# Attention and recurrent gates on one core: the keys centred by means, slab 0 in whole halves, the orders of five engines redone

**Profile.** How to read it: one execution, slowest core, us unless ns; L and a number is a source line. 1 busy time by engine, 2 the same in 40 slices (tenths; PEclk the granted TensorE clock), 3 DMA queues, 4 the chain that set the end, 5 groups by cost and what they waited for, 6 DMA issues and landing times.

```text
span 103.6 us, 1890 instructions
## 1 busy us (share of the span) xinstructions
PE 97.7 (94%) x620; PEld 86.4 (83%) x620; DVE 74.6 (72%) x194; ACT 49.8 (48%) x107; POOL 33.6 (32%) x60
## 2 busy tenths in 40 slices
PE   6999999989999999999999999999999999999930
PEld 6999896979997789887888888999988888899920
DVE  0455598999999989996841899999923014798980
ACT  0516997336288970177316932643204163721630
POOL 5005329539881069670600007005000040000540
PEclk9999999999999999999999999999999999999997
DMA  2999999900000000000000000000200002400066
GB/s 33 276 366 427 403 399 387 331 32 0 9 0 3 0 0 0 0 0 6 0 0 0 0 0 0 3 0 6 101 0 0 0 0 82 171 6 28 23 206 199
DMA packets 5465, 9.06 MB, mean 87 GB/s; under 512 B 464, under 2 KB 3408, under 8 KB 5456
## 3 DMA queue, kind: packets, MB, share of 16 engines
q1 hardware_dynamic: 4448, 6.77, 18.3%
q10 hardware_dynamic: 1008, 2.18, 5.9%
HBM read 6.85 MB, written 2.10 MB: 86 GB/s over the span
## 4 chain that ended last, share of the span: by engine, by line
PE 71%; DMA 10%; DVE 9%; SPq 2%; POOL 2%; issue 1%; ACT 1%; DVEq 0%; POOLq 0%; ACTq 0%
PE p_ring L1068 33%; PE p_ring L1120 11%; DMA XX<-xx 10%; PE p_ring L1147 9%; PE p_ring L1129 5%; PE p_slab L1046 4%; PE p_scores L993 2%; PE p_slab L1035 1%; PE p_slab L1036 1%; DVE X L782 1%; DVE st L679 1%; PE p_slab L1171 1%; PE p_scores L1171 1%; DVE st L617 1%; PE p_probsT L1011 1%
## 5 line engine op out<-in xcount | busy, mean ns | idle before, releaser
L457 ACT ACTIVATE gate<-p_ring,bias 128x512 f32<-128x512 f32 x24 | 16.4, 691 | 27.7 <-PE p_ring L1129 21.0
L1068 PE MATMUL p_ring<-HT_hi,W_lo 128*128 128x512 f32 (+1 forms) x56 | 15.7, 364 | 0.0
L1068 PE MATMUL p_ring<-HT_hi,W_hi 128*128 128x512 f32 (+1 forms) x56 | 15.7, 369 | 0.0
L1068 PE MATMUL p_ring<-HT_lo,W_hi 128*128 128x512 f32 (+1 forms) x56 | 14.8, 363 | 0.0
L1068 PEld LDWEIGHTS p_ring<-HT_hi,W_lo 128*128 128x128 f32 x56 | 9.8, 188 | 1.7
L1068 PEld LDWEIGHTS p_ring<-HT_lo,W_hi 128*128 128x128 f32 x56 | 9.6, 188 | 1.4
L1068 PEld LDWEIGHTS p_ring<-HT_hi,W_hi 128*128 128x128 f32 x56 | 9.1, 189 | 1.3 <-issue 0.2
L717 DVE SCALAR_TENSOR_TENSOR add<-gate 128x512 f32<-128x512 f32 x8 | 5.5, 687 | 5.4 <-ACT gate L457 5.4
L340 POOL TENSOR_TENSOR U_lo<-U,U_hi 128x256 fp32r<-128x256 f32 x8 | 6.2, 803 | 9.4 <-ACT U_hi L487 6.2
L737 DVE SCALAR_TENSOR_TENSOR C_lo<-C,C_hi 128x512 fp32r<-128x512 f32 x8 | 5.4, 683 | 4.2 <-ACT C_hi L466 4.2
L360 POOL TENSOR_TENSOR XX<-head,XX 128x512 f32<-128x512 f32 x2 | 2.6, 1296 | 17.8 <-ACT head L472 17.8
(11 more groups left out here) (146 smaller groups left out, 228.1 us busy)
## 6 DMA issues: line engine op xcount, KB each, us to landing
X<-x SPq DMA_DIRECT2D x2, 512.0 KB, 10.2
XX<-xT SPq DMA_DIRECT2D x2, 512.0 KB, 6.9
out<-XX SPq DMA_DIRECT2D x3, 256.0 KB, 2.2
out<-X SPq DMA_DIRECT2D x3, 256.0 KB, 2.2
XX<-xx ACTq DMA_DIRECT2D x2, 256.0 KB, 6.4
XX<-xx SPq DMA_DIRECT2D x2, 256.0 KB, 6.1
XX<-xx SPq DMA_DIRECT2D x1, 512.0 KB, 10.3
XX<-xx ACTq DMA_DIRECT2D x1, 512.0 KB, 10.4
```

Of the source, the lines that this page charges most:

```text
L457: nc.scalar.activation(gate[:, q, oc], p_ring[n % RING][:], ACT.Tanh, bias=bias[:, c:c + 1], scale=1.0 if q == 2 else 0.5).then_inc(s_act, 1)
L1068: last = mm(bank[:, half(h)], w[:, k, q, oc * P:(oc + 1) * P], ht[:, STEPS * g + t, k, half(h)], start=(start and k == 0), stop=(stop and ...
```

**Old kernel.**

- median of 3 runs: 104.78 us (104.63 to 105.25)
- profiled execution: 105.29 us, span 103.6 us
- granted clock of TensorE, mean: 0.994
- TensorE matmul busy: 97.7 us (94%)
- VectorE busy: 74.6 us (72%)
- ScalarE busy: 49.8 us (48%)
- GpSimd busy: 33.6 us (32%)
- chain that ended last: PE 71%, DMA 10%, DVE 9%, SPq 2%, POOL 2%

**Task.**

```python
xn = layernorm(x)
T = einsum('bqh,oh->bqo', ctx, W) + b                 # keys and values
x = x + relu((softmax(xn @ T^T) @ ctx) @ W.T + b)
# softmax(..) @ ctx @ W.T + b equals softmax(..) @ T, as the probabilities sum to 1
xn = layernorm(x)
c = in_c
for t in range(2):
    f, i = sigmoid(xn[t] @ wf.T + c @ uf.T + bf), sigmoid(xn[t] @ wi.T + c @ ui.T + bi)
    c = f * c + i * tanh(xn[t] @ wc.T + c @ uc.T + bc)
x = x + tanh(xn @ wo.T + c @ uo.T + bo)
```

**Patch.** The mean over the features of T is no longer taken out by centring W before a second set of matmuls. The column means of W (already at hand in `w_mean`) are multiplied with the context in one matmul per half, with every output row alike; ScalarE copies the result, and VectorE forms `Tc_T` from the plain product, the centred bias and this mean in one instruction. The matmul for the mean of the bias has one column in place of 80. Slab 0 comes in two transfers, each with the rows and the transposed x of one half, on two queues, in place of four. The last output piece is summed, passed through tanh and added in two halves of 128 columns. The orders of the calls on GpSimd, ScalarE, VectorE and TensorE are redone; the places at the start are shown here.

```diff
-            for h in range(2):
-                sp.dma_start(XX[:, 0, h, 0], xx[:, 0, h, 0]).then_inc(l_x[0, h], 16)
+            sp.dma_start(XX[:, 0, 0], xx[:, 0, 0]).then_inc(l_x[0, 0], 16)
...
-            for h in range(2):
-                act.dma_start(XX[:, 0, h, 1], xx[:, 0, h, 1]).then_inc(l_xT[f"0_{h}"], 16)
+            act.dma_start(XX[:, 0, 1], xx[:, 0, 1]).then_inc(l_x[0, 1], 16)
...
-            def tc_copy(oc):
-
-                act.wait_ge(s_tcps, oc + 1)
-                act.wait_ge(s_bc, 1)
-                nc.scalar.add(Tc_T[:, oc], p_tc[oc][:, 0:STEPS * KEYS], b_c[:, oc:oc + 1]).then_inc(s_tc, 1)
+            def t_mean():
+
+                act.wait_ge(s_tmps, 1)
+                nc.scalar.copy(T_mean[:], p_tmean[:, 0:STEPS * KEYS]).then_inc(s_tmean, 1)
...
+            t_mean()
             t_copy(1)
             t_copy(0)
-            tc_copy(1)
+            exponentials(0, 0)
+            u_hi(0)
             t_rows_copy()
-            u_hi(0)
-            exponentials(0, 0)
-            t_hi()
+            exponentials(0, 1)
             probs_T_copy(0, 0, 2)
-            exponentials(0, 1)
+            u_hi(1)
             w_hi(0)
             w_hi(1)
             probs_T_copy(0, 2, TILES)
             exponentials(1, 0)
             exponentials(1, 1)
+            t_hi()
             h_hi(0, 0)
...
             def output(g, j, t=None):
 
+                if (g, t) == (1, 1):
+                    for i, c in enumerate(parts(g, t)):
+                        dve.wait_ge(s_tanh, halves(g, j, t) + i)
+                        x1 = x_steps(g, j, t, t + 1)[:, 0, c]
+                        nc.vector.tensor_tensor(x1, head[:, j, t, c], x1, ALU.add).then_inc(s_y[1], 1)
+                    return
...
-            def w_centered(k):
-
-                dve.wait_ge(s_wmean, k + 1)
-                nc.vector.tensor_scalar(W_c[:, k], CW[:, k, 0:D], w_mean[:, k, 0:1], None,
-                                        ALU.subtract).then_inc(s_wc, 1)
...
             def tc_copy(oc):
 
-                dve.wait_ge(s_tcps, oc + 1)
                 dve.wait_ge(s_bc, 1)
-                nc.vector.tensor_scalar(Tc_T[:, oc], p_tc[oc][:, 0:STEPS * KEYS], b_c[:, oc:oc + 1], None,
-                                        ALU.add).then_inc(s_tc, 1)
+                dve.wait_ge(s_tps, oc + 1)
+                dve.wait_ge(s_tmean, 1)
+                nc.vector.scalar_tensor_tensor(Tc_T[:, oc], p_t[oc][:, 0:STEPS * KEYS], b_c[:, oc:oc + 1],
+                                               T_mean[:], ALU.add, ALU.subtract).then_inc(s_tc, 1)
...
             stats1(1, 0)
             stats1(1, 1)
-            t_lo()
+            score_max(1)
             reciprocal(0, 2, TILES)
             normalise(0, 2, TILES)
-            score_max(1)
+            residual(0, 0)
             max_scaled(1)
-            residual(0, 0)
+            stats1(2, 0)
             stats2(0, 0)
             residual(0, 1)
             reciprocal(1)
             stats2(0, 1)
-            normalise_again(1)
             layernorm(0, 0)
             layernorm(0, 1)
             normalise(1)
+            normalise_again(1)
+            stats1(2, 1)
+            h_lo(0, 0)
             layernorm(0, 2)
             layernorm(0, 3)
+            t_lo()
...
-            def tc_transposed(k):
-
-                pe.wait_ge(s_wc, k + 1)
-                t_transposed(W_c, k, p_tc, s_tcps)
+            def keys_mean(k):
+
+                pe.wait_ge(l_cw[k], 16)
+                pe.wait_ge(s_wmean, k + 1)
+                last = mm(p_tmean[:, 0:STEPS * KEYS], w_mean[:, k, 0:1].to_broadcast([P, P]), CW[:, k, D:],
+                          start=(k == 0), stop=(k == KC - 1))
+                if k == KC - 1:
+                    last.then_inc(s_tmps, 1)
...
-            keep_warm(35, p_ring[0])
+            keep_warm(28, p_ring[0])
+            bias_mean()
+            keys_mean(0)
             t_transposed(CW, 0, p_t, s_tps)
-            keep_warm(1, p_ring[0])
-            bias_mean()
+            keys_mean(1)
             t_transposed(CW, 1, p_t, s_tps)
-            tc_transposed(0)
-            tc_transposed(1)
-            fill(3, p_rows, s_bc, 1)
-            t_rows()
+            keep_warm(3, p_slab[1])
             scores(0, 0, 2)
-            fill(2, p_uc0, s_bc, 1)
             scores(0, 2, TILES)
...
             scores(2)
-            fill(1, p_rows, s_trc, 1)
             h_turn(0, 0)
+            fill(2, p_rows, s_trc)
             probs_turn(1)
-            h_turn(0, 1)
+            fill(1, p_rows, s_trc)
             gate_h(0, 0, 0, 0)
             gate_h(0, 0, 2, 0)
-            gate_h(0, 0, 1, 0)
+            gate_h(0, 0, 3, 0)
             gate_l(0, 0, 0, 0)
             gate_wlo(0, 0, 0, 0)
-            gate_l(0, 0, 1, 0)
-            gate_h(0, 0, 0, 1)
...
+            gate_l(0, 0, 3, 0)
+            h_turn(0, 1)
```

More of the change, by code:

```diff
@@ L168, in build @@
         l_x = {(s, h): sem(f"l_x{s}_{h}") for s, h in ((0, 0), (0, 1), (1, 0), (1, 1), (2, 0), (3, 0))}
-        l_xT = {n: sem(f"l_xT{n}") for n in ("0_0", "0_1", 2, 3)}
+        l_xT = {n: sem(f"l_xT{n}") for n in (2, 3)}
         stored = [sem(f"stored{j}") for j in range(TILES)]
@@ L372, in _ @@
             w_lo(0, 0)
-            t_mixed()
+            w_lo(0, 1)
             deviation2(0, 0)
             deviation2(0, 1)
-            w_head_lo(0)
-            w_lo(0, 1)
             w_lo(0, 2)
             w_lo(1, 0)
+            deviation1(2)
+            t_mixed()
+            u_lo(1, 0)
             w_lo(1, 1)
-            deviation1(2)
             w_lo(1, 2)
             deviation2(1, 0)
+            u_lo(0, 1)
             deviation2(1, 1)
-            u_lo(1, 0)
-            u_lo(0, 1)
+            deviation1(3)
             u_lo(1, 1)
+            w_head_lo(0)
             u_lo(0, 2)
@@ L468, in head_tanh @@
             def head_tanh(g, j, t=None):
+                if (g, t) == (1, 1):
+                    for i, c in enumerate(parts(g, t)):
+                        act.wait_ge(s_pre, halves(g, j, t) + i)
+                        nc.scalar.activation(head[:, j, t, c], head[:, j, t, c], ACT.Tanh).then_inc(s_tanh, 1)
+                    return
                 a, b = (0, STEPS) if t is None else (t, t + 1)
@@ L540, in _ @@
             exponentials(1, 1)
+            t_hi()
             h_hi(0, 0)
-            w_head_hi()
+            probs_T_copy(1)
             h_hi(0, 1)
-            probs_T_copy(1)
             probs_hi_again(1)
+            exponentials(2, 0)
+            exponentials(2, 1)
             gate_tanh(0, 0, 0)
@@ L548, in _ @@
             gate_tanh(0, 0, 2)
-            exponentials(2, 0)
-            exponentials(2, 1)
-            gate_tanh(0, 0, 3)
             h_hi(1, 0)
             h_hi(1, 1)
+            gate_tanh(0, 0, 3)
+            w_head_hi()
+            probs_T_copy(2)
             gate_tanh(0, 0, 4)
-            probs_T_copy(2)
             gate_tanh(0, 0, 5)
             probs_hi_again(2)
-            u_hi(1)
             c_hi(0, 0, 0)
             c_hi(0, 0, 1)
[L561 to L565, removed]
             exponentials(3, 0)
             exponentials(3, 1)
+            gate_tanh(0, 1, 0)
+            gate_tanh(0, 1, 1)
+            h_hi(2, 0)
+            h_hi(2, 1)
+            gate_tanh(0, 1, 2)
+            probs_T_copy(3)
+            gate_tanh(0, 1, 3)
             u_head_hi()
-            gate_tanh(0, 1, 3)
             gate_tanh(0, 1, 4)
-            c_hi(0, 1, 0)
             gate_tanh(0, 1, 5)
-            probs_T_copy(3)
             probs_hi_again(3)
@@ L774, in last_sum @@
                 bank = p_ring[n % RING] if t == 0 else p_last
-                nc.vector.tensor_tensor(head[:, TILES - 1, t], bank[:, 0:D], c_head[:], ALU.add).then_inc(s_pre, 1)
+                for c in parts(g, t):
+                    nc.vector.tensor_tensor(head[:, TILES - 1, t, c], bank[:, c], c_head[:, c], ALU.add).then_inc(s_pre, 1)
             def output(g, j, t=None):
+                if (g, t) == (1, 1):
+                    for i, c in enumerate(parts(g, t)):
+                        dve.wait_ge(s_tanh, halves(g, j, t) + i)
+                        x1 = x_steps(g, j, t, t + 1)[:, 0, c]
+                        nc.vector.tensor_tensor(x1, head[:, j, t, c], x1, ALU.add).then_inc(s_y[1], 1)
+                    return
                 a, b = (0, STEPS) if t is None else (t, t + 1)
@@ L892, in _ @@
             state_add(0, 0, 1)
-            bias_later()
+            score_max(3)
             state_sum(0, 0, 1)
             residual(2, 0)
+            c_lo(0, 0, 0)
+            stats2(2, 0)
             residual(2, 1)
-            stats1(3, 0)
-            stats2(2, 0)
-            c_lo(0, 0, 0)
             c_lo(0, 0, 1)
+            max_scaled(3)
             stats2(2, 1)
@@ L903, in _ @@
             layernorm(2, 1)
-            stats1(3, 1)
+            reciprocal(3)
             layernorm(2, 2)
-            score_max(3)
+            layernorm(2, 3)
```

(132 more changed lines are left out.)

110 lines of the change are left out of this document (52 added, 58 removed).

**Forecast.** The prediction took TensorE to bound the kernel after about 23 us, until about 95.7 us. It summed 104.78 - 0.3 (DMA) - 0.3 (overlap at the start) + 0.7 (work and stall behind the start) = 104.9 us, between 103.4 and 106.2.

**After the run.** The kernel now needs 2.3% more time.

| | before | after | after, measured a second time |
|---|---|---|---|
| median | 104.70 us (4 runs) | 107.25 us (4 runs) | 106.86 us (6 runs; before beside it 105.00 us, 17 runs) |
| ratio to before, 95% interval | | 1.0233 (1.0174 to 1.0292) | 1.0158 (1.0106 to 1.0210) |
| profiled execution, span | 105.29 us, 103.6 us | 107.34 us, 105.6 us | 106.18 us, 104.5 us |

The change made the kernel slower by 1.6 to 2.3%. The medians are of all executions; the ratios leave out those that ran over 1.5% longer than the fastest of their kernel, here one of 110.59 us and one of 110.44 us. The page of the kernel after: span, busy time, and the 40 slices of TensorE and VectorE.

A forecast was written before the change was run, and what follows sets the result against it.

The forecast's parts named there:

- the likeliest case within 1%: Whole kernel: time within 1% of before, chance 0.42; faster by over 1% 0.30, slower by over 1% 0.28.
- TensorE is full from 23 us on, so only the start, the end and new waits count: After about 23 us TensorE bounds the kernel until about 95.7 us; gains only before the first gate pass or after the last matmul.
- work and stall added behind the start: After the first gate pass: H's second transpose (0.63 us) and its low half waiting for more statistics, 0.7 us in all.
- The centred keys about 1 us sooner: At the start: two weight passes off VectorE and two matmuls off TensorE make keys about 1 us sooner; little survives.
- Slab 0 lands 0.5 us behind its first half, slab 1 0.3 us sooner: Input DMA: slab 0 whole some 0.5 us after its earlier first half; larger transfers may bring slab 1 0.3 us forward.
- VectorE's stretch up to the layer norm comes out even: VectorE before the layer norm at 20.77 us: T_two's 0.69 us leaves, slab 2 statistics of 0.75 us enter; even.
- A gain of 0.6 us at the start: Before the first gate pass: 0.3 us from the DMA and 0.3 us from overlap at the start.
- The end in two halves: 0: Last tanh in two halves pays a fixed cost twice and overlaps more: net 0.
- The rival named, early keys at 103.5 us: Early keys bring first attention, residual and layer norm 1.3 us forward, TensorE staying full: 103.5 us; faster by over 1%: 0.30.

**Why the prediction was wrong.**

The prediction was 104.9 us (103.4 to 106.2), with the likeliest case within 1%; the measurement was 107.25 us, and 106.86 us when taken again.

**The main cause.** The redone orders let TensorE wait behind its first gate pass, where it had hardly waited before. From the first gate pass to the last matmul it needed 75.84 us before and 78.16 us after, 2.32 us more. Four new waits make 2.24 us of it: 1.07 us ahead of the attention of slab 1, 0.41, 0.57 and 0.19 us ahead of transposes of H (the layer norm's result). The second transpose of H for slab 0, which now stands behind the first gate pass, adds 0.44 us (4 starts 0.11 us apart); the rest, about -0.4 us, is smaller waits and a slightly quicker spacing of the matmuls. Two moves, of VectorE's first biases and of GpSimd's deviations, and nothing else edited, brought the stretch to 76.88 us, 1.28 less, and the median from 107.25 to 105.28 us, ratio to before 1.0023 (0.9978 to 1.0068). What the median fell beyond 1.28 us is not shown to be the work of the moves: the changed kernel itself gave 106.86 us when measured again. With the orders of before put back behind the new start the stretch was 76.58 us, but the kernel took 107.27 us, as the first gate pass then came at 24.49 us, behind an H that GpSimd's operations had held.

**The largest wait**, 1.07 us, came for the most part from an operation of 4 columns. `bias`, the halved gate biases that VectorE makes ahead of the low part of the probabilities, took 0.17 us before and 1.31 us after, because GpSimd was adding `T_one`, the part of T that the attention multiplies by (25.27 to 26.57 us), and VectorE's operation ended only 0.03 us behind it. With the biases put ahead of the low part of T it took 0.17 us again, the low part of the probabilities came 1.33 us sooner, TensorE's wait fell to 0.34 us, which now ended with `T_one` itself, and the time was 106.60 us. `T_one` stands that late for two reasons, both read from the traces. On the new way to the keys the uncentred copy of T waits for the centred one and its transpose for the scores, so T's rows were copied at 13.24 us in place of 9.37. Then the redone lists of ScalarE and GpSimd put it further back: its inputs were done at 20.42 us (13.25 before), and two low parts of W and a deviation still stood ahead of it on GpSimd, so that it started at 25.27 us in place of 17.36. With the orders of before behind the new start it ran at 22.30 us and held the layer norm's H; no run put it where nothing hangs on VectorE. The Trainium skill, "SBUF — State Buffer", section "Who interferes with whom", says that the two engines share a pair of ports, and that when an operation of one has it, an operation of the other that needs it is blocked until it ends. The ends 0.03 us apart agree, and so does the run with the biases moved. It does not hold for every operation of GpSimd: in that run `bias` took its 0.17 us inside the power operation of a deviation.

**Step by step.**

- *TensorE is full from 23 us on, so only the start, the end and new waits count.* Right, and here stands the step that failed: work and stall added behind the start were put at 0.7 us and measured 2.32 us. The 0.7 us counted a moved transpose and a low half of H behind more statistics; it held nothing for VectorE's operations being held by GpSimd's, nor for what stands ahead of a deviation (the layer norm's scale, a power operation) on GpSimd's list. The wait of 0.41 us shows how such delays add up: with the biases alone moved it was gone, though the low part of U still stood between the two deviations, and with the deviations alone moved 0.32 us of it was left.
- *The centred keys about 1 us sooner.* They were done at 9.28 us in one execution and at 7.50 us in another, 8.85 before. What decides is when TensorE's clock rises: with the new start they were done at 7.34 to 7.66 us where it rose by 5.15 us (four profiles) and at 8.99 to 9.28 us where it rose at 8.35 us or later (five). Before, it rose at 6.66 us, so like is not compared with like.
- *Slab 0 lands 0.5 us behind its first half, slab 1 0.3 us sooner.* Slab 0 landed whole at 7.06 and 7.38 us on its two queues, 0.3 us behind the first halves of before (6.77 and 7.11) and 1.2 us ahead of the second ones (8.41 and 8.58). Slab 1 landed at 11.76 and 11.93 us in place of 12.94 and 13.11, so 1.2 us sooner, where 0.3 us was said. In the profiled execution VectorE took it up only at 13.23 us, as the keys had held its list.
- *VectorE's stretch up to the layer norm comes out even.* It did: 20.54 us against 20.77.
- *A gain of 0.6 us at the start.* Measured 0.31 us with a late rise of the clock, and 1.50 us with an early one, in the same kernel, both against the one profile of before. Part of either is the second transpose of H, which now stands behind that point and is paid for there.
- *The end in two halves: 0.* Right: 4.64 us from the last matmul's start, 4.62 before.

So the first gate pass did come sooner, by how much hangs on the clock, and 2.3 us of new waiting and work behind it outweighed that. The rival named, early keys at 103.5 us, needs what no execution had: TensorE without new waits.

**What stays open.** With both moves TensorE still needs 1.04 us more than before from the first gate pass on. The moved transpose is 0.44 of it, `T_one` ending late 0.34, a wait of 0.19 ahead of the moved transpose and a wait for slab 2's H 0.45 (two H took 1.49 us under two `W_lo`), less the spacing; that is read from the trace and was not undone. Whether the new keys and the larger transfers alone, with orders made for them, would be a gain is open as well. How often the clock rises late is known from ten profiles only, so the share of it in 107.25 us can't be given better than by the two medians, 0.4 us apart.

**What to carry to other kernels.**

A TensorE that is busy all the time gives no slack: before an order is redone, follow each other engine's list to the next thing that TensorE waits for, and not only the sum of its work. When VectorE and GpSimd run side by side, keep small VectorE operations on which TensorE hangs away from long GpSimd ones, as one of 4 columns cost 0.73 us of TensorE's time here. Ask also what an unurgent GpSimd operation will meet in its new place: the low part of U, moved behind the two deviations, held two H instead. Where executions of one kernel differ by a microsecond, look at when the clock rose before a difference is put down to the edit.

**What the runs showed of the hardware.**

- Two VectorE operations, `bias` and H, each with its tensor input in SBUF, ended with the GpSimd subtraction or addition that they met: `bias` 0.17 to 1.31 us under `T_one`, two H 0.70 to 2.08 us under `W_lo` and `T_one`, two H 0.74 to 1.15 us under `U_lo`. Wherever they met in the ten profiles, `bias` ended 0.03 us behind GpSimd's operation and H 0.15 us. The statistics of a slab were not held, though they read SBUF: a pair took its usual 0.75 us at 17.23 us, inside two `W_lo` from 17.15 to 18.59 us. One that reads PSUM was not held either: the low part of the probabilities took 0.69 us at 24.24 us, inside a `T_one` from 24.07 to 25.36 us. And not every GpSimd operation holds: `bias` took 0.17 us at 24.26 us, inside the power operation of a deviation from 24.11 to 25.12 us.
- The clock of the start rose between 3.58 and 9.96 us in ten profiles, though TensorE began at 0.82 us with the same matmuls on ones, 28 or 35, in each; in two executions of one kernel it rose at 9.36 and at 4.67 us. Until then records of 154 columns followed each other in 0.26 us, afterwards in 0.13, which is the step from 1.2 to 2.4 GHz. The Trainium skill, "TensorE: Matmul & The Clock Gate", section "What's actually happening", says that the moment of the transition differs from run to run of the same kernel, by half a microsecond to either side; here it differs by 4.69 us between those two executions, and the measurement decides.
- Behind 2.09 us in which TensorE waited at 22 us, its granted clock fell at 24.06 us and stood at the lower level until 27.48 us. That was the changed kernel with the orders of before behind its start; with `T_one` left out of it as well TensorE waited 1.55 us at 23 us, and the clock did not fall.
- With two transfers of 512 KB in place of four of 256 KB, slab 1 and the gate weights queued behind them landed 1.2 us sooner; in all nine profiles with the larger transfers slab 1 was whole at 11.76 to 12.29 us, against 13.11 us in the one before.
